# One PSUM bank per ScalarE move in the count stage of a graph network

## The diff under test

Every move and zeroing of ScalarE takes one PSUM bank (one tile) in place of two, in even and odd rows alike. A row has 13 moves, 13 zeroings and 13 writes to HBM in place of 7, `cleared` counts up by one each time, and ScalarE loads seven packed words per row in place of four.

```diff
-MOVES = TILES // 2 + 1
+MOVES = TILES
...
-        both = k.sb(c, "both", [1, NB, 8], i32)
+        both = k.sb(c, "both", [1, NB, MOVES + 1], i32)
...
-                    step(ts(both[:, 0::2, 0:6], by_line[:, 0::2, 1:12:2], 2, None, ALU.logical_shift_right))
-                    step(ts(both[:, 0::2, 6:7], by_line[:, 0::2, 12:13], 2, None, ALU.logical_shift_right))
-                    step(ts(both[:, 1::2, 0:7], by_line[:, 1::2, 0:13:2], 2, None, ALU.logical_shift_right))
-                    step(nc.vector.tensor_copy(both[:, :, 7:8], both[:, :, 6:7]))
+                    step(ts(both[:, :, 0:MOVES], by_line, 2, None, ALU.logical_shift_right))
+                    step(nc.vector.tensor_copy(both[:, :, MOVES:MOVES + 1], both[:, :, MOVES - 1:MOVES]))
...
-        nought = k.sb(c, "nought", [P, 4 * SW], fp32)
+        nought = k.sb(c, "nought", [P, 2 * SW], fp32)
...
-        EVEN = [(u, 2) for u in range(0, TILES - 1, 2)] + [(TILES - 1, 1)]
-        ODD = [(0, 1)] + [(u, 2) for u in range(1, TILES, 2)]
...
-                    for j, (unit, n) in enumerate(ODD if par else EVEN):
-                        tiles = slice(2 * unit, min(2 * (unit + n), NSLAB))
-                        sp.wait_ge(taken, MOVES * i + j + 1)
+                    for unit in range(TILES):
+                        tiles = slice(2 * unit, min(2 * unit + 2, NSLAB))
+                        sp.wait_ge(taken, MOVES * i + unit + 1)
                         sp.dma_start(by_block[:, i, tiles, :], line[:, par, tiles, :]).then_inc(line_out[par], 16)
...
-                    for j, (unit, n) in enumerate(ODD if par else EVEN):
+                    for j in range(TILES):
                         act.wait_ge(stepped, ((ends[j // 2] >> 10) if j % 2 else ends[j // 2]) & (PACK - 1))
-                        tiles = slice(2 * unit, min(2 * (unit + n), NSLAB))
-                        at = (first + unit) % 8 * 2 * SW
+                        tiles = slice(2 * j, min(2 * j + 2, NSLAB))
+                        at = (first + j) % 8 * 2 * SW
                         bank = flat[:, at:at + (tiles.stop - tiles.start) * SW]
                         nc.scalar.activation(line[:, par, tiles, :].rearrange("p a n -> p (a n)"), bank, ACT.Relu,
                                              accum_out=parts[:, bass.ds(i, 1), j]).then_inc(taken, 1)
                         act.wait_ge(taken, MOVES * i + j + 1)
-                        nc.scalar.copy(bank, nought[:, 0:(tiles.stop - tiles.start) * SW]).then_inc(cleared, n)
+                        nc.scalar.copy(bank, nought[:, 0:(tiles.stop - tiles.start) * SW]).then_inc(cleared, 1)
...
-                k.ends = k.sb(c1, "ends", [1, NB, 4], i32)
+                k.ends = k.sb(c1, "ends", [1, NB, (MOVES + 1) // 2], i32)
```

## The computation

```python
def _L0_gnn_ref(node_embed, edges, W, b):
    h = node_embed @ W.T + b
    src = edges[:, 0]
    dst = edges[:, 1]
    deg = jax.ops.segment_sum(jnp.ones_like(src, dtype=h.dtype), src, num_segments=N) + 1.0
    dinv = deg ** (-0.5)
    m = h * dinv[:, None]
    agg = jax.ops.segment_sum(m[dst], src, num_segments=N) + m
    return agg * dinv[:, None]

def _mean_agg(x, src, dst, n):
    s = jax.ops.segment_sum(x[src], dst, num_segments=n)
    ...
x = x + _L0_gnn_ref(_layernorm(x, axis=-1), edge_index_t, L0_gnn_W, L0_gnn_b)
x = x + _L0_ffn_ref(...)
x = x + _L1_gnn_ref(...)
x = x + _L1_ffn_ref(...)
```

## The kernel as it stood

| what | before |
|---|---|
| median of 3 runs | 4770.7 us (4759.3 to 4771.24) |
| the profiled execution: its time, its span | 4768.51 us, 4767.0 us |
| granted TensorE clock, mean of the span | 0.889 |
| first and last matmul of the count stage start at | 622.2, 1460.8 us |
| count stage, 960 to 1120 us: TensorE, VectorE, ScalarE busy | 107.36, 148.84, 125.94 of 160 us |
| the same stretch: granted clock, DMA share | 0.94, 0.54 |
| DMA issues `counts<-line` | 270 of 512 KB, 24 of 384 KB, and smaller ones |

### One profiled run, no edit

How to read it: one execution, slowest core, us unless ns; L and a number is a source line. 1 busy time by engine, 2 the same in 40 slices (tenths; PEclk the granted TensorE clock), 3 DMA queues, 4 the chain that set the end, 5 groups by cost and what they waited for, 6 DMA issues and landing times. The chain is left out here.

```text
span 4767.0 us, 56504 instructions
## 1 busy us (share of the span) xinstructions
PE 3698.9 (78%) x17495; PEld 2592.5 (54%) x17567; DVE 2628.4 (55%) x3264; ACT 1364.4 (29%) x2559; POOL 534.1 (11%) x535
## 2 busy tenths in 40 slices
PE   5921256666665999998898889999789998539991
PEld 3511122222223666665566468888368887438881
DVE  6699779898995344433785457777311111323442
ACT  3300068787875222222232200000200000123441
POOL 2200100000000000000120500000200000241114
PEclk9955679999998999999898999999899999569996
DMA  2000055555555777775201367777567786232215
GB/s 70 0 0 0 19 197 195 191 196 190 197 194 184 230 237 236 229 229 172 67 0 39 117 257 302 299 299 302 169 274 303 312 316 268 70 126 71 80 45 170
DMA packets 451446, 816.68 MB, mean 171 GB/s; under 512 B 17433, under 2 KB 419827, under 8 KB 437248
## 3 DMA queue, kind: packets, MB, share of 16 engines
q1 hardware_dynamic: 431488, 754.36, 44.5%
q0 software_dynamic: 19840, 60.91, 3.6%
HBM read 585.48 MB, written 229.72 MB: 171 GB/s over the span
## 5 line engine op out<-in xcount | busy, mean ns | idle before, releaser
L783 PE MATMUL acc<-wide,hot 128*128 128x512 bf16 x2140 | 569.6, 414 | 283.5 <-ACT acc L762 114.2
L999 PE MATMUL cS<-m_parts,turned 128*128 128x512 f32 x2401 | 707.9, 416 | 1.4 <-DVE turned L939 0.3
L727 DVE TENSOR_TENSOR wide<-ramp,twice 128x8192 bf16<-128x8192 bf16 x138 | 609.5, 4417 | 0.0
L1762 PE MATMUL f1A<-u_parts,f_piece 128*128 128x512 f32 x2401 | 556.0, 392 | 22.2 <-DMA f_piece<-counts 22.2
L1762 PE MATMUL f2A<-u_parts,f_piece 128*128 128x512 f32 x2401 | 551.5, 392 | 23.8 <-DMA f_piece<-counts 23.8
L783 PEld LDWEIGHTS acc<-wide,hot 128*128 128x128 bf16 x2208 | 228.6, 104 | 624.2 <-issue 483.9
L1762 PEld LDWEIGHTS f2A<-u_parts,f_piece 128*128 128x128 f32 x2401 | 453.4, 189 | 122.3 <-DMA f_piece<-counts 26.4
L1762 PEld LDWEIGHTS f1A<-u_parts,f_piece 128*128 128x128 f32 x2401 | 451.7, 189 | 117.3 <-DMA f_piece<-counts 22.9
L999 PEld LDWEIGHTS cS<-m_parts,turned 128*128 128x128 f32 x2401 | 408.9, 190 | 58.5 <-DVE turned L939 8.7
L939 DVE CAST turned<-cT 128x512 fp32r<-128x512 bf16 x294 | 202.3, 688 | 428.0 <-PE cT L986 425.4
L759 ACT ACTIVATE line<-acc 128x1024 f32<-128x1024 f32 (+1 forms) x343 | 318.3, 928 | 160.2 <-PE acc L783 155.6
(11 more groups left out here) (358 smaller groups left out, 4461.6 us busy)
## 6 DMA issues: line engine op xcount, KB each, us to landing
f_piece<-counts SPq DMA_DIRECT2D x50, 3200.0 KB, 10.6
rows<-counts SPq DMA_DIRECT2D x49, 3200.0 KB, 12.4
f_piece<-counts SPq DMA_DIRECT2D x50, 3072.0 KB, 10.4
counts<-line SPq DMA_DIRECT2D x270, 512.0 KB, 2.8
h_raw<-in_L_ffn_w SPq DMA_DIRECT2D x16, 1024.0 KB, 7.3
rest<-p_res POOLq DMA_DIRECT2D x14, 896.0 KB, 4.7
f_old<-rest SPq DMA_DIRECT2D x48, 256.0 KB, 10.6
counts<-line SPq DMA_DIRECT2D x24, 384.0 KB, 2.4
```

What stands on the lines that cost most here:

```text
L727: tt(made[:, par, :, :].rearrange("p s (m a) -> p s m a", a=2), ramp[:, lowest:lowest + w].rearrange("p (o m a) -> p o m a", o=1, a=2).to_ ...
L783: last = nc.tensor.matmul(places[:, bass.ds(slot, 1), :].rearrange("p a n -> p (a n)").bitcast(fp32), hot[:, par, s, :], wide[:, par, s, : ...
L999: last = nc.tensor.matmul(pS[par][:, :, :].rearrange("p a d -> p (a d)"), tile[:, n, :], m_parts[:, b, :, :].rearrange("p a d -> p (a d)") ...
L1762: last = nc.tensor.matmul(pA[par][j][:, :, :].rearrange("p a d -> p (a d)"), tile[:, b - lo_b, j * P:(j + 1) * P], u_parts[:, b, :, :].rea ...
```

## Measured

Change in run time: +0.88%.

The changed kernel is slower: 4807.47 us (4805.45 to 4810.74) against 4768.06 us, a ratio of 1.0088 with a 95% interval of 1.0076 to 1.01. The profiled execution spans 4804.0 us against 4767.0 us, and the 37 us lie in the count stage alone: its matmuls start from 621.7 to 1497.1 us, 875.4 us, against 838.6 us before.

What follows compares the result with a forecast made beforehand. Count stage bounded between VectorE's 778 us and the present 839; ScalarE's 769 us of moves plus 25 of loads gave 794, with a little loss about 805, 34 us less: kernel 4737 us, 8 times in 10 between 4712 and 4770.

Steps and rivals of the forecast that it cites:

- the load of seven words into ScalarE's registers: Count stage, ScalarE, once per row: seven loaded words may add some 0.5 us each row, 25 us in all.
- the sum: ScalarE's own time in the count stage: 769 us for 49 rows of moves and zeroings plus 25 us of loads, 794 us.
- The price of a move: ScalarE in the count stage: a one-bank move with its zeroing takes 1.24 us, where a pair costs 1.08 a bank.
- The waits that were to shrink: Count stage: TensorE gets banks earlier, so its 114.2 us of waits for zeroing and VectorE's 76.0 us behind them shrink.
- co-limiting: Count stage: ScalarE, at 794 us of its own, comes to limit beside VectorE, at most 778 us; stage about 805 us.
- The way to a slower kernel: ScalarE's work per move not hidden behind a 0.59 us copy: 1.4 us a bank, stage 887, kernel 4818 us; slower 0.14.
- The writes: Extra writes to HBM in the count stage go to a queue half idle and cost nothing on this path.

## Looking back

### Why the prediction was wrong

The prediction was 4737 us, faster, with 4712 to 4770 as its range; 4807.5 us is outside it, on the other side.

- **Where it failed: the load of seven words into ScalarE's registers, which the sum added at some 0.5 us per row and 25 us in all.** The seven words make a row of 28 bytes, and loading it took 2.06 us (median) where the four words of 16 bytes had taken 0.51 us. The prediction named no measured load behind its 0.5 us. The load stands between the last zeroing of one row and the first move of the next, and all but its first 0.3 us or so has nothing beside it: ScalarE stood idle 109.0 us ahead of its moves, 2.2 us per row. The prediction had 769 us of moves and zeroings plus 25 us of loads; with 109 in place of 25 that sum becomes 878 us, and the stage measured 875.4 us. This is the main cause, and it is shown by undoing it: with the same thirteen moves and the words laid out as rows of eight, all loaded, the load took 0.80 us, the idle time fell to 61.1 us and the kernel took 4757.8 us, 49.7 us less than the changed kernel and 8.5 us less than the kernel before.
- **The price of a move was right.** 1.24 us a bank was forecast and measured, and the thirteen moves and zeroings of a row took, for example, from 1113.45 to 1129.19 us: 15.7 us, as forecast.
- **The waits that were to shrink did so only in part, even with the short load.** The forecast was that TensorE gets a bank earlier when banks come free one by one, so that its waits, and VectorE's behind them, shrink. With the words in rows of eight TensorE waited 154.1 us for ScalarE's zeroing where it had waited 114.2, so that step failed; VectorE waited 65.9 us for TensorE where it had waited 76.0. The kernel was faster than before by 0.17% (0.08 to 0.27%), 8.5 us where 34 were forecast. VectorE's 10.1 us are of that size, but no run isolates them: the mean granted TensorE clock of the count stage was also higher, 0.94 against 0.91. Even then ScalarE spent 61.1 us idle where the sum allowed 25; the load of 0.80 us and three turns of the loop, each a gap of 3.2 to 3.4 us, are in it. The stage, 827.8 us from its first to its last matmul, is again near 769 + 61 = 830 us: ScalarE sets it.
- **ScalarE was to become co-limiting, that is, to share the limit with VectorE; it became the limit alone.** VectorE's waits for TensorE grew from 76.0 to 110.6 us. Where ScalarE had waits of its own, they hid most of such a load; where it had few, most of it counted: put into the kernel before, with its moves of two banks and its 155.6 us of waits for TensorE, the long load cost 27.3 us of the some 84 us by which the loads grew; in the kernel with one bank a move it cost 49.7 of some 62 us.
- **The way to a slower kernel that the prediction named did not happen.** It was that the work around each move no longer hides behind the shorter copy, at 1.4 us a bank. It gave 4818 us, near the time measured, for a cause that the measured 1.24 us a bank rules out. A near number is no evidence for a cause.
- **The writes cost nothing that shows,** as forecast: with all 13 writes a row and the short load the kernel was faster than before. What the writes cost by themselves was not tried.

The price could have been read ahead. TensorE loads six words per batch into its registers in rows of 24 bytes, and the trace of the kernel before shows what that takes:

```profile
L775 PEldq TENSOR_LOAD <-slots x138: 815/1478/5926, 615.9 to 1452.7; - x138
```

With 1.48 us per row, the median of these loads, in place of 0.5, the sum would have been 769 + 72 = 841 us, no faster than the 838.6 us of before. The Trainium skill, in "Runtime: NRT & Kernel Launch", section "Instruction fetch mechanics", puts the runtime's loads of sequencer registers from HBM at about 200 ns per register. Taken over to the loads here, which read SBUF, that figure gives an estimate of 1.4 us for seven words. The runs agree for seven words in rows of 32 bytes (1.40 us), and differ elsewhere: 0.29 us a word in rows of 28 bytes, 0.10 us a word for eight words in rows of 32, so the layout has to be measured.

### What to carry to other kernels

When a change cuts work into smaller pieces, look at what runs once per outer step on the sequencer of the engine that becomes the limit: register loads are not counted as busy, and here most of the idle time behind them appeared as a wait for another engine (75.8 of ScalarE's 109.0 us). Ask the trace for the line of the load itself, and size it from a load of like shape. Try laying out the words that an engine loads into registers in rows of 16 or 32 bytes, and loading the whole row: here an unused eighth word made the kernel 25 us faster than loading seven.

### What the runs showed of the hardware

- A register load's time follows how the row lies in memory more than how many words it has. Medians: 0.51 us for four words (rows of 16 bytes), 0.80 us for eight (rows of 32), 1.40 us for seven of eight (rows of 32), 2.06 us for seven (rows of 28). In the changed kernel the loads at 1111.2 and 1128.9 us took 2.07 and 1.50 us in rows that follow one another, for the same seven words; their starts differ by 28 bytes. From the fifth row on, every fourth load of that kernel, 112 bytes on, took 0.98 to 1.52 us, and the others 1.98 to 2.10. TensorE's loads of six words (rows of 24 bytes) took mostly 0.82 us and 1.5 to 2.5 us in turns in the kernel before. All this would fit if four words, counted from the start of a row that lies on a multiple of 16 bytes, came as one, and other words singly: one, two, four and seven fetches for 0.51, 0.80, 1.40 and 2.06 us. That is an inference, which takes it that the first row lies on such a multiple; no run tried other word counts on ScalarE. It does not explain all: loads of four words took 0.31 and 0.56 us in turns, and the same rows of seven words took 2.23 us (median) beside moves of two banks and 2.06 beside moves of one.
- In all five kernels the longest load is that of the fourth row, which starts near 680 us: 1.08 us in the kernel before, 6.65 in the changed one. From 660 to 690 us of the kernel before the DMA engines were busy all the time (a share of 1.00, against 0.65 in the 20 us ahead and 0.54 in the 30 us behind). Whether that is what the loads met was not tried.
